# One block for all stages, and padding rows at a fixed place ahead of each expert's rows

## The chip, the core and the metric

One Trainium2 chip, of which the program uses one core. The metric is device time in microseconds (us) of the whole program. TensorE is written PE, its weight loads PEld, VectorE DVE, ScalarE ACT, GpSimd POOL and SyncE SP, as the profile writes them. The profile counts from the first instruction of the profiled execution.

## What is computed

A transformer layer on 2048 tokens of width 256: a layer norm with modulation, windowed attention with 16 heads, a residual, a second layer norm with modulation, a router that picks 4 of 16 experts for each token, the experts, one shared expert, and the last residual. The part that matters here, cut:

```python
h = _layernorm(x) * (1 + cb) + sb
scores = abs(u * silu(g)); probs = softmax(scores)
_, idx = top_k(probs + extra_bias, 4)
w = take_along_axis(1 + probs * extra_scale, idx)
for each expert e:
    y += (silu(h @ Wg[e].T) * (h @ Wu[e].T)) @ Wd[e].T * coeff[:, e]
x = x + gb * (y + silu(h @ Sg.T) * (h @ Su.T) @ Sd.T)
```

## The kernel before

The program has three functions, run in this order: `project_qkv` (queries, keys, values), `attention_and_routing` (16 tiles of 128 tokens, then the router's tail for the last two pairs of tiles), and `experts_and_output` (79 steps of 128 rows for the routed experts, then 16 tiles of the shared expert). Each engine has its instructions in the order in which the code writes them, and engines wait for each other through semaphores. The first two functions write into one block; `experts_and_output` opens a second one. Between two blocks all five engines meet at a barrier (in the profile: L1886).

**Rows for the experts.** Each token's normalised row (288 floats: the row, 16 weights, 16 result places) goes to four places of the scratch tensor `xs_scr` in device memory. Expert e owns the rows from e times `CAP`, and a token's rank among that expert's tokens is its row there. POOL sends 128 tokens at a time by an indirect DMA (`send_rows`, L140), 64 sends in all, each counted on one of four semaphores `disp`. The last two pairs of tiles have 16 sends, which stand at the end of POOL's work in this function.

**Padding.** The experts' steps read 128 rows at once, so behind each expert's last row stand 128 empty rows from the input `pads`. Where they go depends on the counts: DVE makes the table `pad_i` (L1095, L1096), and then `fill_up` (L156) reads a row number and issues one DMA of 128 rows for each expert, 11 on SP and 5 on ACT. `pad_st` counts them.

**The table of steps.** `steps_table` on DVE (L1095 to L1118) makes from the counts, for each of the 79 steps, the row of `xs_scr` where it begins and its expert, and ends with `step_i` (L1118), which SP, ACT and PE read.

**Weights.** ACT issues the load of the weights of experts 8 to 14 into `raw` with four DMAs (L162, L163, semaphore `w_rest`) near the end of attention. Then `split_hi` (L146, L147) rounds the weights of one expert to the high halves, `gu_hi` and `dn_hi`. DVE (`gu_low`, L1687) and POOL (`dn_low`, L1580) subtract them from the weights, which gives the low halves in `lo`, in the place of `raw`. `HI_IN_TAIL` and `HI_AHEAD` say how many experts ACT splits at the end of the router and ahead of the steps (11 and 13); `LO_AHEAD` how many low halves DVE makes ahead of the steps (5, three of them ahead of the first `x_lo`), and `LOW_STEPS` behind which steps it makes the others.

**A step.** SP loads 128 rows (`x_st`, L1476), PE transposes them (L1751), ACT and DVE make a high and a low half of that (`x_hi` L1512, `x_lo` L1635), PE multiplies by the gate and up weights (GU, L105), ACT and DVE apply the gate (L1518, L1647), PE transposes again (L1761), ACT and DVE split (L1525, L1640), PE multiplies by the down weights (YP, L105), DVE scales (L1655), and POOL scatters the 128 results (L1601). SP's first load waits for `pad_st` and for all of `disp`.

SP's last work in `attention_and_routing` is to store the last tile's residual (`keep_x1`, L727), the last pair's normalised rows (`keep_h2`, L734), and its 11 paddings.

Of the kernel before, what the change touches and what calls it, by code (L numbers as in the profile page):

```python
# [38 lines left out]
TB_PAD, TB_COL = 2, 20  # L39
# [5 lines left out]
HI_IN_TAIL, HI_AHEAD, LO_AHEAD = 11, 13, 5  # L45
LOW_STEPS = (0, 1, 3, 4, 5, 7, 8, 9, 11, 12, 13)
# [101 lines left out]


def fill_up(nc, eng, A, T, low, high):  # L150


    for e in range(low, high):
        row = eng.value_load(T["pad_i"][0:1, e:e + 1])
        row = nc.s_assert_within(row, 0, NE * CAP, skip_runtime_bounds_check_because="a count of at most 2048 rows")
        eng.dma_start(T["xs_scr"][bass.ds(row, P), :], A["pads"][e * P:(e + 1) * P, :]).then_inc(T["pad_st"], 16)  # L156
# [424 lines left out]
def attention_and_routing(nc, A, T, ctx, own):  # L581
# [11 lines left out]
    def sem(name):  # L593
        return own.enter_context(nc.semaphore(name))
# [43 lines left out]
    count, steps_c, pad_i, step_i = T["count"], T["steps_c"], T["pad_i"], T["step_i"]  # L638
# [16 lines left out]
    x1_st, h2_st = sems("x1_st", 4), sems("h2_st", 2)  # L655
    r_mm, r_act, r_dve, r_pool, rank_mm, p_dve = [sem(x) for x in ("r_mm", "r_act", "r_dve", "r_pool", "rank_mm", "p_dve")]
    cnt_mm, cnt_cp, tb, col_mm, step_tab = [sem(x) for x in ("cnt_mm", "cnt_cp", "tb", "col_mm", "step_tab")]
# [42 lines left out]
    def _(eng):  # L700
# [75 lines left out]
        keep_x1(LAST, 3)  # L776
        keep_h2(PAIRS - 1, 1)
        eng.wait_ge(tb, TB_PAD)
        fill_up(nc, eng, A, T, 0, 11)
# [7 lines left out]
    def _(eng):  # L787
# [102 lines left out]
        eng.wait_ge(tb, TB_PAD)  # L890
        fill_up(nc, eng, A, T, 11, NE)
# [4 lines left out]
    @block.gpsimd  # L896
    def _(eng):
        eng.nop(nofuse=True).then_inc(r_pool, RP_OPS)
        eng.wait_ge(T["mod_cp"], 4)
        eng.wait_ge(T["e_ld"], 64)  # L900
        eng.wait_ge(T["z_st"], 32)

        for t in range(4):
            r = P * t
            eng.dma_start(T["xs_scr"][NE * CAP + r:NE * CAP + r + P, :], A["spare"][r:r + P, :]).then_inc(disp[t], 16)

        for p in range(2):
            for k in range(2):
                r = PLACES + NE * P + (2 * p + k) * P
                eng.dma_start(T["ys_scr"][r:r + P, :], A["pads"][0:P, 0:D]).then_inc(T["sent"][p], 16)  # L910

        def dispatch(g, j):

            eng.wait_ge(r_pool, RP_OPS * g + 2 * RP_OPS)
            eng.wait_ge(p_dve, P_OPS * g + P_OPS)
            plain(eng)
            send_rows(eng, T, 2 * (g % 2) + j, slots(g).start + j, g % 2)

        def tile(n, t, e, i):
            if isinstance(n, int) and n == 2:  # L920
                eng.wait_ge(st_mm, 8)
                eng.memset(K2[0][VALID:VALID + 1, :, 0:CH].bitcast(F32), 0.0).then_inc(kv_zero, 1)
                eng.wait_ge(kv_zero, 1)
            if t % 2 == 1:
                if runs(n, 3):
                    modulate(eng, e - 1, n // 4 - (t == 1) if n >= 7 else None)
                if runs(n, 5):
                    weights(eng, e - 2, n - 5)
            elif n >= 6:
                dispatch(e - 3, 0)  # L930

                eng.wait_ge(st_mm, 4 * n + 5)
                dispatch(e - 3, 1)

        each_tile(tile)
        for j in range(2):
            dispatch(PAIRS - 3, j)
        weights(eng, PAIRS - 2, TILES - 4)
        for g in (PAIRS - 2, PAIRS - 1):
            for j in range(2):  # L940
                dispatch(g, j)

    @block.vector
    def _(eng):
# [136 lines left out]
        def steps_table():  # L1081
# [3 lines left out]
            n_t, cum, before, shift, pads = [tab[:, i, :] for i in range(5)]  # L1085
# [9 lines left out]
            c.mark(eng.tensor_tensor(pads, e_cap, count[:, :], ALU.add)).wait()  # L1095
            c.mark(eng.tensor_copy(pad_i[:, :], pads))  # L1096
            assert c.k == TB_PAD
# [6 lines left out]
            c.mark(eng.tensor_tensor(before, cum, n_t, ALU.subtract)).wait()  # L1104
            c.mark(eng.scalar_tensor_tensor(out=shift, in0=before, scalar=-float(P), in1=e_cap, op0=ALU.mult, op1=ALU.add))
# [243 lines left out]
def experts_and_output(nc, A, T, out, ctx, own):  # L1349
# [65 lines left out]
    block = ctx.enter_context(nc.Block())  # L1415
# [43 lines left out]
    def _(eng):  # L1459
# [18 lines left out]
        eng.wait_ge(pad_st, 16 * NE)  # L1478
# [28 lines left out]
    def _(eng):  # L1507
# [31 lines left out]

        for s in range(2):  # L1540
            pick(s, s)
# [35 lines left out]
    def _(eng):  # L1577
# [5 lines left out]
        for e in range(3):  # L1583
            dn_low(e)
        load_raw(eng, A, T, NE - 1, NE, w_last)
# [46 lines left out]
    def _(eng):  # L1632
# [57 lines left out]
        for e in range(3):  # L1690
            gu_low(e)
        x_lo(0, 0)
        x_lo(1, 1)
        for e in range(3, LO_AHEAD):
            gu_low(e)
# [50 lines left out]
    def _(eng):  # L1746
# [50 lines left out]

        transpose_x(0, 0, 1)
# [43 lines left out]
def program(nc, A, out):  # L1842
    with ExitStack() as keep:
# [5 lines left out]
        for name, shape, dt in (("ident", [P, P], F32), ("iota_e", [P, 2, NE], F32), ("gb", [P, D], F32), ("count", [P, NE], F32),  # L1849
                                ("h2", [P, 6, HW], F32), ("ids", [P, TILES], F32),  # L1850
                                ("steps_c", [P, 2 + NE], F32), ("pad_i", [P, NE], I32), ("step_i", [1, 2, P], I32),
# [3 lines left out]
        for name in ("w_first", "w_rest", "pad_st", "w_hi2", "q_spread"):  # L1855
            T[name] = keep.enter_context(nc.semaphore(name))
        T["sent"] = [keep.enter_context(nc.semaphore(f"sent{p}")) for p in range(2)]


        with ExitStack() as last_use:  # L1860
# [25 lines left out]
        with ExitStack() as shared:  # L1886
# [6 lines left out]
            T["block"] = shared.enter_context(nc.Block())  # L1893
# [12 lines left out]
def constants():  # L1906
# [16 lines left out]
    iotas = np.broadcast_to(np.stack([e, e * CAP]), (P, 2, NE))  # L1923
# [55 lines left out]
```

## Time and profile before

| | |
|---|---|
| median of three runs | 601.24 us (599.46 to 602.79) |
| the profiled execution | 604.11 us |
| its span, first to last instruction | 602.3 us |
| PE busy | 512.0 us, 85% of the span |
| DVE busy | 399.5 us, 66% |
| POOL busy | 296.3 us, 49% |
| ACT busy | 280.2 us, 47% |

The page cuts the span into 40 slices of about 15 us, each with a digit for the busy share. A DMA answer of the trace shows, for a stretch, how busy the core's 16 DMA engines are: each queue's packets, megabytes, and the time that its packets took as a share of 16 engines' time in that stretch. Queue q1 is SP's, q10 ACT's, q0 POOL's.

### The profile page before, as it was taken

The page shows a single profiled execution, that of the slowest core. Times are in us where ns is not written, and L with a number is a line of the kernel's source. Part 1 is how long each engine was busy: PE and PEld are TensorE (multiplying, and loading weights), DVE is VectorE, ACT ScalarE, POOL GpSimd, SP SyncE. Part 2 cuts the span into 40 slices and gives each one's busy share as a digit, 9 for nine tenths or more (in the row PEclk, how much of TensorE's full clock was granted, in tenths as well). Part 3 has the DMA queues.
Part 4 walks back from the last instruction along what each step waited for, and adds up shares of the span by engine and source line. Part 5 has one row for each costly group of instructions (what it writes and reads, how often), then busy time and mean ns, then how long its engine had stood idle before and what let it go on. Part 6 is the DMA issues. An engine that isn't in the chain of part 4 may idle for free. (4 is left out here: it accounts for less than half of the span.)

```text
span 602.3 us, 12428 instructions
## 1 busy us (share of the span) xinstructions
PE 512.0 (85%) x3571; PEld 482.5 (80%) x3571; DVE 399.5 (66%) x1153; ACT 280.2 (47%) x734; POOL 296.3 (49%) x330
## 2 busy tenths in 40 slices
PE   1596988899999998999953038899999999999996
PEld 0296987799989898898943027799999999999996
DVE  2687754024667778768677369877777777685465
ACT  1243645323555454634317246455655555663331
POOL 5554660000105446445566669954444444455994
PEclk9887989559999999999965559999999999999999
DMA  7133899138866548462257744333444434445961
GB/s 230 42 122 117 237 315 331 38 95 190 221 149 178 150 134 217 130 173 79 93 179 253 253 132 145 104 116 127 131 131 131 127 123 127 131 152 191 414 237 76
DMA packets 63479, 98.21 MB, mean 163 GB/s; under 512 B 10051, under 2 KB 48706, under 8 KB 62070
## 3 DMA queue, kind: packets, MB, share of 16 engines
q1 hardware_dynamic: 50328, 58.21, 35.1%
q0 software_dynamic: 9136, 32.53, 14.4%
q10 hardware_dynamic: 3950, 6.68, 3.5%
q8 instruction: 31, 0.51, 0.4%
q14 instruction: 34, 0.28, 0.2%
HBM read 60.69 MB, written 40.04 MB: 167 GB/s over the span
## 5 line engine op out<-in xcount | busy, mean ns | idle before, releaser
L1601 POOL DMA_INDIRECT ys_scr<-h,ids_st x59 | 60.9, 1032 | 67.5 <-DVE h L1655 63.3
L140 POOL DMA_INDIRECT xs_scr<-h,slot_u x64 | 62.6, 979 | 54.3 <-PE TB L1210 26.8
L105 PE MATMUL GU<-gu_hi,xT 128*128 x316 | 83.8, 347 | 1.9 <-DVE xT L1635 1.9
L832 ACT ACTIVATE prob<-TB 128x512 f32<-128x512 f32 x64 | 38.2, 597 | 74.6 <-PE TB L1210 73.9
L1220 PE MATMUL O<-raw,prob 128*128 128x99 f32 x512 | 71.6, 290 | 0.0
L105 PE MATMUL YP<-dn_hi,aT 88*128 x316 | 67.0, 304 | 4.6 <-DVE aT L1640 3.8
L1525 ACT ACTIVATE aT<-HT 88x256 fp32r<-88x256 f32 (+1 forms) x95 | 37.8, 399 | 66.0 <-PE HT L1761 66.0
L1220 PEld LDWEIGHTS O<-raw,prob 128*128 128x128 f32 x512 | 67.0, 206 | 0.0
L1647 DVE TENSOR_TENSOR h_act<-GU,g_act 128x176 f32<-128x176 f32 (+1 forms) x95 | 35.2, 370 | 47.8 <-ACT g_act L1518 47.7
L105 PEld LDWEIGHTS YP<-dn_hi,aT 88*128 88x128 f32 x316 | 47.6, 188 | 11.3 <-issue 7.8
L953 DVE TENSOR_REDUCE neg_m<-SB 128x4 f32<-128x512 f32 x64 | 42.3, 686 | 18.6 <-PE SB L1198 18.2
L105 PEld LDWEIGHTS GU<-gu_hi,xT 128*128 128x128 f32 x316 | 51.9, 191 | 2.5 <-issue 2.4
L1640 DVE TENSOR_TENSOR aT<-HT,aT 88x256 fp32r<-88x256 f32 (+1 forms) x95 | 42.0, 442 | 15.5 <-ACT aT L1525 6.4
L1518 ACT ACTIVATE g_act<-GU 128x176 f32<-128x176 f32 (+1 forms) x95 | 32.4, 341 | 42.5 <-PE GU L105 42.4
L105 PE MATMUL GU<-lo,xT 128*128 x158 | 51.4, 325 | 0.0
L1751 PE MATMUL XT<-ident,x_st 128*128 128x128 f32 x190 | 37.2, 278 | 15.8 <-DMA x_st<-xs_scr 15.7
L1210 PEld LDWEIGHTS TB<-gu_hi,dn_hi 97*128 97x128 f32 x256 | 42.5, 209 | 3.2
L105 PE MATMUL QB<-gu_hi 128*128 128x256 f32 (+1 forms) x192 | 36.2, 355 | 10.1 <-DVE gu_hi L456 6.8
L105 PE MATMUL YP<-lo,aT 88*128 x158 | 44.2, 280 | 0.0
L1198 PEld LDWEIGHTS SB<-dn_hi,gu_hi 97*128 97x128 f32 x256 | 41.6, 204 | 3.2
L105 PEld LDWEIGHTS QB<-gu_hi 128*128 128x128 f32 x192 | 34.2, 231 | 10.9 <-DVE gu_hi L456 7.2
L1751 PEld LDWEIGHTS XT<-ident,x_st 128*128 128x128 f32 x190 | 26.6, 143 | 19.4 <-DMA x_st<-xs_scr 16.6
(223 smaller groups left out, 1280.4 us busy)
## 6 DMA issues: line engine op xcount, KB each, us to landing
x_st<-xs_scr SPq DMA_DIRECT2D x79, 144.0 KB
dn_hi<-k_scr SPq DMA_DIRECT2D x48, 192.0 KB, 3.7
planes<-ys_scr POOLq DMA_DIRECT2D x8, 1024.0 KB, 17.0
k_scr<-raw SPq DMA_DIRECT2D x8, 768.0 KB, 6.3
dn_hi<-q_scr SPq DMA_DIRECT2D x24, 256.0 KB, 4.4
q_scr<-raw SPq DMA_DIRECT2D x8, 512.0 KB, 3.9
raw<-in_egu SPq DMA_DIRECT2D x8, 352.0 KB
raw<-in_x SPq DMA_DIRECT2D x36, 64.0 KB, 3.9
```

What stands on the lines that cost most here:

```text
L105: mm = eng.matmul(out, a, b, start=(i + j == 0), stop=(i == len(pairs) - 1 and j == 2))
L140: eng.indirect_dma_start(T["xs_scr"], bass.IndirectOffsetOnAxis(ap=T["slot_u"][:, par, t % 2, k:k + 1], axis=0), T["h2"][:, row, :], None) ...
L832: eng.activation(prob[:, q, :], TB[q % 2][:, :], ACT.Exp, scale=SCALE).then_inc(exp_done, 1)
L953: eng.tensor_reduce(neg_m[:, p2, 4 * q:4 * q + 4], SB[q % 2][:, :].rearrange("p (h x) -> p h x", h=4), AX.X, ALU.max, negate=True).then_in ...
L1198: mm = eng.matmul(bank[:, hh * P:(hh + 1) * P], queries(t, 4 * q + hh), keys(par, 4 * q + hh, j), start=False, stop=True, skip_group_check ...
L1210: mm = eng.matmul(bank[:, hh * P:(hh + 1) * P], keys(par, 4 * q + hh, j), queries(t, 4 * q + hh), start=False, stop=True, skip_group_check ...
L1220: mm = eng.matmul(O[:, head // 8, at:at + WIDE * VC], prob[:, q, hh * P:(hh + 1) * P], VW[:, bass.ds(HEADS * n + head, WIDE), :].rearrange ...
L1525: eng.activation(aT[0:rows, p2, 0, 0:k, :], HT[p2][0:rows, 0:k * P].rearrange("p (k x) -> p k x", k=k), ACT.Copy).then_inc(aT_hi, 1)
L1601: eng.indirect_dma_start(ys, bass.IndirectOffsetOnAxis(ap=ids_st[:, r:r + 1].bitcast(U32), axis=0), results(r % 8), None).then_inc(sent[q] ...
L1640: eng.tensor_tensor(aT[0:rows, p2, 1, 0:k, :], HT[p2][0:rows, 0:k * P].rearrange("p (k x) -> p k x", k=k), aT[0:rows, p2, 0, 0:k, :].bitca ...
L1647: eng.tensor_tensor(h_act[:, p2, 0:width], up, g_act[:, p2, 0:width], ALU.mult).then_inc(gated, 1)
L1751: mm = eng.transpose(XT[t % 2][:, k * P:(k + 1) * P], x_st[:, t, k * P:(k + 1) * P], ident[:, :])
```

## The change

The diff without the parts that only pass names on:

```diff
-TB_PAD, TB_COL = 2, 20
+TB_COL = 18
+PADS = 8
-HI_IN_TAIL, HI_AHEAD, LO_AHEAD = 11, 13, 5
-LOW_STEPS = (0, 1, 3, 4, 5, 7, 8, 9, 11, 12, 13)
+HI_IN_TAIL, HI_AHEAD, LO_AHEAD = 11, 13, 6
+LOW_STEPS = (0, 1, 2, 3, 5, 6, 8, 9, 11, 12)
...
-def fill_up(nc, eng, A, T, low, high):
-    for e in range(low, high):
-        row = eng.value_load(T["pad_i"][0:1, e:e + 1])
...
-        eng.dma_start(T["xs_scr"][bass.ds(row, P), :], A["pads"][e * P:(e + 1) * P, :]).then_inc(T["pad_st"], 16)
...
         keep_x1(LAST, 3)
+        for i in range(PADS):
+            at = slice(i * NE // PADS, (i + 1) * NE // PADS)
+            eng.dma_start(T["xs_scr"][0:NE * CAP, :].rearrange("(e r) d -> e r d", e=NE)[at, 0:P, :],
+                          A["pads"].rearrange("(e r) d -> e r d", e=NE)[at]).then_inc(T["pad_st"], 16)
         keep_h2(PAIRS - 1, 1)
-        eng.wait_ge(tb, TB_PAD)
-        fill_up(nc, eng, A, T, 0, 11)
...
             split_hi(eng, T, e)
-        eng.wait_ge(tb, TB_PAD)
-        fill_up(nc, eng, A, T, 11, NE)
         eng.wait_ge(T["w_rest"], 64)
...
             for j in range(2):
                 dispatch(g, j)
+        eng.nop(nofuse=True).then_inc(T["all_sent"], 1)
...
-            c.mark(eng.tensor_tensor(pads, e_cap, count[:, :], ALU.add)).wait()
-            c.mark(eng.tensor_copy(pad_i[:, :], pads))
-            assert c.k == TB_PAD
+            c.mark(eng.tensor_tensor(ends, e_cap, count[:, :], ALU.add))
...
-            c.mark(eng.tensor_tensor(before, cum, n_t, ALU.subtract)).wait()
-            c.mark(eng.scalar_tensor_tensor(out=shift, in0=before, scalar=-float(P), in1=e_cap, op0=ALU.mult, op1=ALU.add))
+            c.mark(eng.scalar_tensor_tensor(out=shift, in0=cum, scalar=-float(P), in1=ends, op0=ALU.mult, op1=ALU.add))
...
-    block = ctx.enter_context(nc.Block())
+    block = T["block"]
...
-        eng.wait_ge(pad_st, 16 * NE)
+        eng.wait_ge(T["step_tab"], 1)
+        eng.wait_ge(pad_st, 16 * PADS)
...
         for e in range(3):
             dn_low(e)
+        eng.wait_ge(T["cnt_cp"], 1)
+        for t in range(4):
+            eng.wait_ge(T["x1_st"][t], 32 * (TILES // 4) + 32)
         load_raw(eng, A, T, NE - 1, NE, w_last)
...
-        for e in range(3):
+        eng.wait_ge(T["all_sent"], 1)
+        for e in range(LO_AHEAD):
             gu_low(e)
         x_lo(0, 0)
         x_lo(1, 1)
-        for e in range(3, LO_AHEAD):
-            gu_low(e)
...
-    iotas = np.broadcast_to(np.stack([e, e * CAP]), (P, 2, NE))
+    iotas = np.broadcast_to(np.stack([e, e * CAP + P]), (P, 2, NE))
```

ACT's picks and PE's first transpose also wait for `step_tab` now. Expert e's rows begin 128 rows later, at e times `CAP` plus 128; the 128 rows ahead of them are the empty ones, and the expert's windows are counted back from its last row. The empty rows no longer depend on the counts.

SP, from the end of attention to the first rows for the experts (x_scr and h_scr hold the last residual and the last normalised rows, x_st receives 128 rows for a step). Before, with 9 more of the three rows of one padding left out at "...":

```order
189 L727 DMA x_scr<-raw 64x256 [waits res_done]
190 L727 DMA x_scr<-raw 64x256
191 L734 DMA h_scr<-h 64x2x256 [waits h2_ready]
192 L734 DMA h_scr<-h 64x2x256
193 L154 TENSOR_LOAD pad_i [waits tb]
194 L156 ISA
195 L156 DMA xs_scr<-in_pads 16x2304
...
226 L1886 UNCONDITIONAL_BRANCH [waits h2_st1,disp1,x1_st1,x1_st2,disp0,x1_st3,h2_st0,x1_st0]
227 L1458 UNCONDITIONAL_BRANCH [waits barrier_Pool_Activation_PE_DVE_SP_release]
228 L1428 TENSOR_LOAD step_i [waits disp2,disp1,disp3,disp0,pad_st]
229 L1476 ISA
230 L1476 DMA x_st<-xs_scr 128x288
```

And now:

```order
189 L721 DMA x_scr<-raw 64x256 [waits res_done]
190 L721 DMA x_scr<-raw 64x256
191 L773 DMA xs_scr<-in_pads 2x3x12288 x8
192 L728 DMA h_scr<-h 64x2x256 [waits h2_ready]
193 L728 DMA h_scr<-h 64x2x256
194 L1450 UNCONDITIONAL_BRANCH [waits h2_st1,disp1,x1_st1,x1_st2,disp0,x1_st3,h2_st0,x1_st0]
195 L1420 TENSOR_LOAD step_i [waits disp1,disp2,disp0,disp3,pad_st,step_tab]
196 L1468 ISA
197 L1468 DMA x_st<-xs_scr 128x288
```

The paddings stand ahead of the last normalised rows, wait for nothing but SP's turn, and have another shape: 16 pieces of 2304 floats in each of 11 DMAs (and 5 more on ACT) became 2 experts by 3 pieces of 12288 floats in each of 8 DMAs. The barrier is gone.

ACT, from the last high halves of the first eight experts to the first rows (xT is the transposed step). Before, with the other four paddings left out at "...":

```order
255 L147 ACTIVATE dn_hi<-raw 88x512
256 L154 TENSOR_LOAD pad_i [waits tb]
257 L156 ISA
258 L156 DMA xs_scr<-in_pads 16x2304
...
271 L146 ACTIVATE gu_hi<-raw 128x704 [waits w_rest]
272 L147 ACTIVATE dn_hi<-raw 88x512
...
277 L1886 UNCONDITIONAL_BRANCH
278 L1506 UNCONDITIONAL_BRANCH [waits barrier_Pool_Activation_PE_DVE_SP_release]
...
283 L1512 ACTIVATE xT<-XT 128x256 [waits xt_mm] x2
```

And now:

```order
255 L148 ACTIVATE dn_hi<-raw 88x512
256 L147 ACTIVATE gu_hi<-raw 128x704 [waits w_rest]
257 L148 ACTIVATE dn_hi<-raw 88x512
...
262 L1499 UNCONDITIONAL_BRANCH
...
267 L1505 ACTIVATE xT<-XT 128x256 [waits xt_mm] x2
```

ACT waits for the weights of experts 8 to 14 right behind the eighth expert. As before, five experts' high halves stand between that wait and the first `x_hi`.

DVE, from the end of the table to the first gate. Before:

```order
691 L1118 CAST step_i<-TB 1x256 [waits col_mm]
692 L1886 UNCONDITIONAL_BRANCH
693 L1631 UNCONDITIONAL_BRANCH [waits barrier_Pool_Activation_PE_DVE_SP_release]
694 L1689 MEMSET h_act 128x2x32
695 L1687 TENSOR_TENSOR lo<-raw,gu_hi 128x704 [waits w_hi2] x3
696 L1635 TENSOR_TENSOR xT<-XT,xT 128x256 [waits xT_hi2] x2
697 L1687 TENSOR_TENSOR lo<-raw,gu_hi 128x704 [waits w_hi2] x2
698 L1647 TENSOR_TENSOR h_act<-GU,g_act 128x176 [waits silu]
```

And now:

```order
689 L1110 CAST step_i<-TB 1x256 [waits col_mm]
690 L1628 UNCONDITIONAL_BRANCH
691 L1686 MEMSET h_act 128x2x32
692 L1684 TENSOR_TENSOR lo<-raw,gu_hi 128x704 [waits w_hi2,all_sent]
693 L1684 TENSOR_TENSOR lo<-raw,gu_hi 128x704 [waits w_hi2] x5
694 L1632 TENSOR_TENSOR xT<-XT,xT 128x256 [waits xT_hi2] x2
695 L1644 TENSOR_TENSOR h_act<-GU,g_act 128x176 [waits silu]
```

All six low halves made ahead now stand before the first `x_lo`, and they wait for POOL's last send in place of the barrier.

## Rows read from the trace of the kernel before

**Rows 1.** The page: PE's busy tenths in 40 slices, and its granted clock.
```profile
PE   1596988899999998999953038899999999999996
PEclk9887989559999999999965559999999999999999
```
**Rows 2.** Timeline, router's tail to first step: start, us, engine, line, operation [idle before].
```profile
308.35 0.39 ACTq L162 DMA_DIRECT2D raw<-in_egu  x1
...
311.42 1.22 SPq L727 DMA_DIRECT2D x_scr<-raw  x2
...
333.93 12.39 SPq L156 DMA_DIRECT2D xs_scr<-in_pads  x11
...
338.52 0.41 DVE L1118 CAST step_i<-TB 1x256 int32<-1x256 f32 x1 [1.10 <-PE TB L1345]
...
343.68 0.96 POOL L140 DMA_INDIRECT xs_scr<-h,slot_u  x1 [0.30 <-issue]
...
351.72 2.06 SPq L1476 DMA_DIRECT2D x_st<-xs_scr  x3
```
**Rows 3.** Waits between 325 and 360 us: us in total, times, longest.
```profile
PE XT L1751 <- DMA x_st<-xs_scr: 15.7, 2, 15.4
DVE h_act L1689 <- PEq L1886: 12.3, 1, 12.3
```
**Rows 4.** Timeline of the first steps, 345 to 400 us.
```profile
351.24 5.69 DVE L1687 TENSOR_TENSOR lo<-raw,gu_hi 128x704 fp32r<-128x704 f32 x3
...
351.85 0.61 ACT L147 ACTIVATE dn_hi<-raw 88x512 fp32r<-88x512 f32 x1
352.37 0.77 ACT L146 ACTIVATE gu_hi<-raw 128x704 fp32r<-128x704 f32 x1
...
353.86 0.69 PE L1751 MATMUL XT<-ident,x_st 128*128 128x128 f32 x2 [15.37 <-DMA x_st<-xs_scr]
354.58 0.38 ACT L1512 ACTIVATE xT<-XT 128x256 fp32r<-128x256 f32 x1 [0.92 <-PE XT L1751]
...
356.85 0.74 DVE L1635 TENSOR_TENSOR xT<-XT,xT 128x256 fp32r<-128x256 f32 x2
...
357.40 0.95 PE L105 MATMUL GU<-gu_hi,xT 128*128 x2 [1.86 <-DVE xT L1635]
357.52 3.17 DVE L1687 TENSOR_TENSOR lo<-raw,gu_hi 128x704 fp32r<-128x704 f32 x2
...
359.56 0.32 ACT L1518 ACTIVATE g_act<-GU 128x176 f32<-128x176 f32 x1 [1.42 <-PE GU L105]
...
360.61 0.33 DVE L1647 TENSOR_TENSOR h_act<-GU,g_act 128x176 f32<-128x176 f32 x1
```
**Rows 5.** DMA queues, 311 to 313 us: packets, MB, share of 16 engines.
```profile
q10 hardware_dynamic: 262, 0.74, 100.2%
```
**Rows 6.** The same, 324 to 326.2 us.
```profile
q10 hardware_dynamic: 199, 0.40, 65.2%
```
**Rows 7.** The same, 19.03 to 19.75 us.
```profile
q1 hardware_dynamic: 22, 0.02, 6.9%
```
**Rows 8.** The same, 562 to 566 us.
```profile
q0 software_dynamic: 264, 1.53, 92.5%
```
**Rows 9.** The same, 333.9 to 347.8 us (paddings and the last sends).
```profile
q1 hardware_dynamic: 343, 1.62, 34.2%
q0 software_dynamic: 470, 1.43, 27.6%
```
**Rows 10.** The same, 308 to 334 us (weights of experts 8 to 14, sends, stores).
```profile
q10 hardware_dynamic: 1566, 3.78, 44.3%
q0 software_dynamic: 688, 2.14, 22.4%
```
**Rows 11.** DMA issues of the whole span: count, KB each, median us to landing.
```profile
xs_scr<-in_pads SPq DMA_DIRECT2D x11, 144.0 KB
xs_scr<-h,slot_u POOLq DMA_INDIRECT x64, 3.9
```

More of the change, by code:

```diff
@@ L147, in split_hi @@
     eng.activation(T["dn_hi"][0:FH, e, :], T["raw"][0:FH, e, W_GU:W_EXP], ACT.Copy).then_inc(T["w_hi2"], 1)
-def fill_up(nc, eng, A, T, low, high):
-    for e in range(low, high):
-        row = eng.value_load(T["pad_i"][0:1, e:e + 1])
-        row = nc.s_assert_within(row, 0, NE * CAP, skip_runtime_bounds_check_because="a count of at most 2048 rows")
-        eng.dma_start(T["xs_scr"][bass.ds(row, P), :], A["pads"][e * P:(e + 1) * P, :]).then_inc(T["pad_st"], 16)
 def load_raw(eng, A, T, low, high, loaded):
@@ L637, in attention_and_routing @@
     h2, slot_u, disp = T["h2"], T["slot_u"], T["disp"]
-    count, steps_c, pad_i, step_i = T["count"], T["steps_c"], T["pad_i"], T["step_i"]
+    count, steps_c, step_i = T["count"], T["steps_c"], T["step_i"]
     X, Y = pb("X", [P, 512]), pb("Y", [P, 512])
@@ L655, in attention_and_routing @@
     x1_st, h2_st = sems("x1_st", 4), sems("h2_st", 2)
+    T["x1_st"] = x1_st
     r_mm, r_act, r_dve, r_pool, rank_mm, p_dve = [sem(x) for x in ("r_mm", "r_act", "r_dve", "r_pool", "rank_mm", "p_dve")]
-    cnt_mm, cnt_cp, tb, col_mm, step_tab = [sem(x) for x in ("cnt_mm", "cnt_cp", "tb", "col_mm", "step_tab")]
+    cnt_mm, tb, col_mm = [sem(x) for x in ("cnt_mm", "tb", "col_mm")]
+    cnt_cp, step_tab = T["cnt_cp"], T["step_tab"]
     block = T["block"]
@@ L1084, in steps_table @@
             c = Chain(eng, tb, 0)
-            n_t, cum, before, shift, pads = [tab[:, i, :] for i in range(5)]
+            n_t, cum, ends, shift = [tab[:, i, :] for i in range(4)]
             part, nothing, j128 = steps_c[:, 0:1], steps_c[:, 1:2], steps_c[:, 2:2 + NE]
@@ L1538, in pick @@
             eng.activation(ids_st[:, r:r + 1], x_st[:, r % 4, bass.ds(IDS + entry, 1)].bitcast(I32), ACT.Copy).then_inc(picked, 1)
+        eng.wait_ge(T["step_tab"], 1)
         for s in range(2):
@@ L1796, in load_entry @@
             return step_entry(eng, 1, s, NE - 1)
+        eng.wait_ge(T["step_tab"], 1)
         transpose_x(0, 0, 1)
@@ L1850, in program @@
                                 ("h2", [P, 6, HW], F32), ("ids", [P, TILES], F32),
-                                ("steps_c", [P, 2 + NE], F32), ("pad_i", [P, NE], I32), ("step_i", [1, 2, P], I32),
+                                ("steps_c", [P, 2 + NE], F32), ("step_i", [1, 2, P], I32),
                                 ("slot_u", [P, 2, 2, TOPK], U32)):
@@ L1854, in program @@
         T["disp"] = [keep.enter_context(nc.semaphore(f"disp{t}")) for t in range(4)]
-        for name in ("w_first", "w_rest", "pad_st", "w_hi2", "q_spread"):
+        for name in ("w_first", "w_rest", "pad_st", "w_hi2", "q_spread", "step_tab", "cnt_cp", "all_sent"):
             T[name] = keep.enter_context(nc.semaphore(name))
         T["sent"] = [keep.enter_context(nc.semaphore(f"sent{p}")) for p in range(2)]
+        whole = keep.enter_context(ExitStack())
+        T["block"] = whole.enter_context(nc.Block())
         with ExitStack() as last_use:
@@ L1892, in program @@
             T["MM"].append(shared.enter_context(nc.sbuf_tensor("MM_1", [MASKS + 1, HEADS * P], F32R)))
-            T["block"] = shared.enter_context(nc.Block())
             with ExitStack() as ctx:
```

## The prediction

> **What bounds the kernel now.** I read the page's slices first. PE is busy for nine tenths nearly everywhere, except at the start and in four slices between about 316 and 361 us, the seam between the router's tail and the experts; there the granted clock is at 0.5, the lower of its two levels, 1.2 of 2.4 GHz [rows 1]. The change touches that seam alone, so its price is read there: by how much does the first product of step 0 move, which starts at 357.40 us [rows 4].
>
> The timeline of the seam, read backwards, says what it waits for. GU waits for `x_lo`, 356.85, and that stood behind three low halves on DVE which began at 351.24, right behind the barrier [rows 4]. The rows themselves were loaded from 351.72 on [rows 2], transposed at 353.86, and rounded by ACT at 354.58 [rows 4]: DVE was the last of these. Ahead of the barrier, POOL's last of 16 sends is issued until 343.68 + 0.96 = 344.64, and SP's eleven paddings until 333.93 + 12.39 = 346.32 [rows 2]. DVE waited 12.3 us at the barrier, and PE 15.4 us for the first rows [rows 3]. So the change takes away what bounds the start of step 0. What comes next is the question, and I look at each thing the first rows need: paddings, sends, the table, ACT's high halves.
>
> **The change part by part.**
>
> *Barrier, table, ACT's paddings.* Without the barrier DVE begins its low halves at 344.64 in place of 351.24. The table loses two instructions on its chain, a few tenths ahead of 338.52 [rows 2]; SP, ACT and PE wait for it now, but it is 5 us ahead of the last send. ACT has 5 DMAs less. These are worth nothing unless the first rows come early.
>
> *DVE's six low halves.* Beside POOL's `dn_low` three took 5.69 us, and two behind them 3.17 [rows 4]. Six: 5.69 + 3 x 1.58 = 10.4 us, so until 355.1 from 344.64; if the rows come later than that, they are hidden.
>
> *The paddings.* They no longer wait for the counts: SP issues them behind the last residual store, 311.42 + 1.22 = 312.64 [rows 2]; with one more microsecond to the first packet, an estimate of half of the 2.1 us from a load's issue at 351.72 to its use at 353.86 [rows 2, 4], they flow from 313.6. The bytes are the same, 16 x 147,456 B (the 144.0 KB of [rows 11]) = 2.36 MB. Their shape is not: 2 outer rows by 3 pieces of 49,152 B, where before each had 16 outer rows. What that does can be read from other transfers. From 311 to 313 us ACT's queue loads 128-row weights alone, and its packets fill 100.2% of 16 engines [rows 5]. From 324 to 326.2 the same queue has only 88-row loads left, and it has work for 65.2% of 16 engines, 10.4, which fits 11, the largest number up to 16 that divides 88 [rows 6]. At 19 us, behind a load of 127 rows in SP's queue (the masks), one engine alone is still busy: 6.9% of 16, 1.1 engines [rows 7]; 127 has no such divisor but 1. So the outer rows set how many engines take part, and I expect 2 outer rows to give **2 engines**, with 1.18 MB each.
>
> The Trainium skill says the same for any shape ("DMA: Bandwidth & Descriptors", section "Why a DMA increments its semaphore by 16 and not by 1"): the slowest dimension that is not 1 is taken on both sides, the engine count is the largest number up to 16 that divides both, and on queues such as SP's these are the lowest-numbered engines, so that all eight transfers would share the same two. The trace agrees with the divisor by its 65.2% and 100.2%; that the engines are the same two each time no row here shows.
>
> An engine's speed: the fastest row is 1.53 MB in 92.5% of 16 x 4 us, 25.8 GB/s [rows 8]; the weights ran at 0.74 MB / 32 us = 23.1 [rows 5], the old paddings at 1.62 MB in 34.2% of 16 x 13.9 us, 21.3 [rows 9]. So 1.18 MB takes 45.7 to 55.4 us on an engine. I take 47 us, near the fast end, because only two engines pull.
>
> These two engines also carry their share of everything else. Per engine from 308 to 334 us that is 44.3% x 26 = 11.5 us of weights and 5.8 us of sends [rows 10], and 27.6% x 13.9 = 3.8 us of sends after that [rows 9]; without the some 3.5 us of weights ahead of 313.6 it is about 17.5 us. The two engines are through with all of it at 313.6 + 47 + 17.5 = **378**, in place of 344.64 + 3.9 = 348.5, when the last send has landed now [rows 2, 11].
>
> *What stands last.* SP's first load needs every padding and every send; ACT's high halves of experts 8 to 12, which stand ahead of `x_hi`, need all four weight DMAs, issued from 308.35 on [rows 2] and so caught on the same engines. All of these have a share on the two engines, and one of them ends at about 378. If the weights are last, ACT needs five pairs of 0.77 + 0.61, 6.9 us [rows 4], then 0.38 for `x_hi`, 0.4 for `x_lo` and gaps: GU at 386. If the paddings are last, the load needs 353.86 - 351.72 = 2.1 us to the transpose, this and `x_hi` 1.1 (to 354.58 + 0.38), `x_lo` and gaps 0.6: GU at 382. I take the middle, 384: +26.6 against 357.40.
>
> On this the skill has a rule too (same page, "Queues, rings and completion order"): an engine goes round its queues packet by packet. With packets of 48 KB against rows of 2 or 3 KB the weights would get one small packet for each large one and end last; by it the sum would lie at the 386 end. No row of this case has such large packets.
>
> *Behind the start.* Between GU and the first gate two low halves (3.17 us) stood on DVE; the gate's input was ready at 359.88, and it ran at 360.61 [rows 4]: 0.7 us come back. One low half fewer stands inside the steps, between nothing and its 1.6 us; I take 0.7. The clock begins at its lower level as before, since PE idled before either start. Sum: 26.6 - 1.4 = **+25**.
>
> Waits that are added: `all_sent` on DVE has the six low halves queued behind it; `cnt_cp` and `x1_st` on POOL have the last expert's weights. Both have 20 us to spare before 378. `keep_h2` on SP lies behind the paddings; its rows are read by the shared expert, far later.
>
> Profiled execution: 604.1 + 25 = 629. The median lies 2.9 us lower, so **626**.
>
> **The rivals.**
>
> *The paddings use six engines or all (2 x 3 pieces).* Then each has 0.39 MB or less, 18.5 us at the slowest, and they are hidden behind the sends, which end at 344.64 + 3.9 = 348.5 at the latest [rows 2, 11]. DVE is last: six low halves until 355.1, first `x_lo` 355.5, GU at 355.8, 1.6 earlier than now, and 1.4 behind the start: -3, **598**; if DVE's whole start of 6.6 us came through, 594.6. For it: the three pieces are separate. Against it: 88 rows use at most 11 engines, though there each row could go anywhere.
>
> *Two engines, but the paddings delay nothing else.* They end at 313.6 + 45.7 = 359.3, the sends and weights with their own speed; GU 3.8 us later at 363.1, +5.7 - 1.4 = +4.3: **606**. It would need packets of other queues to pass in gaps that the rows don't show: in 311 to 313 the share is 100.2%, so packets on an engine run one at a time.
>
> *Slow end of the forecast.* Paddings at 21.3 GB/s, 55.4 us, and weights last: 378 + 8.4 + 8 = 394, 37 later, and 1.4 back: **637**.
>
> **How the numbers follow.** Two engines with everything in line: 0.79, from 612 to 637. Paddings alone in line, about 606: 0.07. Six engines or more, 594 to 599: 0.12. A part too small to tell: 0.02. About 0.5%, 3 us, is what a measurement of this kernel can tell from no change. So slower 0.86, same 0.02, faster 0.12. The range runs from 608 to 638: it leaves out the faster rival and the lowest cases, some 0.18.
>
> **What would show it.** In the profile after: q1 keeping 12 to 13% of 16 engines busy (two of them) from 314 to past 360 us; PE's first transpose of the experts waiting for its rows until some 375 to 380 us; ACT idle ahead of the ninth expert's high halves; DVE's six low halves done long before. If instead paddings' packets end by 340 and GU stands near 356, the engine count is wrong. If two engines show and GU comes before 370, the sharing between queues is what I mis-sized.

## The result, and the profile after

| | before | after |
|---|---|---|
| median, 10 runs each | 601.18 us (599.20 to 603.33) | 627.32 us (617.45 to 629.33) |
| ratio | | 1.0375, 95% interval 1.0321 to 1.0428 |
| the profiled execution | 604.11 us | 626.55 us |
| its span | 602.3 us | 624.7 us |
| last residual store to the first GU of step 0 | 311.42 to 357.40, 46.0 us | 308.20 to 379.66, 71.5 us |
| first GU to the end of the span | 244.9 us | 245.0 us |

The changed kernel is slower by 26.1 us in the medians, 19 to 26 us by the interval. All of it is the seam: from the last residual store to the first GU 25.5 us are added, behind it 0.1. The store itself came 3.2 us earlier in this execution, which is no effect of the change: with the same code ahead of it, it comes between 306.1 and 316.9 us in the runs below. So I count from that store in every run. Some executions are granted the higher clock for longer and are some 10 us shorter (about 591 us in place of 601 for the kernel before); a ratio is formed from the faster executions alone, and where it came to be formed between the two kinds (the runs e5 to e10), I give medians and the seam's own times, and claim nothing below 1% from them.

The 0.1 us behind the seam are two differences that nearly cancel. DVE's last instruction, in before and in after:

```profile
599.44 0.42 DVE L1668 TENSOR_TENSOR to_add<-YP,planes 128x256 f32<-128x256 f32 x1 [1.38 <-PE YP L105]
```
```profile
620.91 0.42 DVE L1665 TENSOR_TENSOR to_add<-YP,planes 128x256 f32<-128x256 f32 x1 [1.42 <-PE YP L106]
```

It starts 242.04 us behind GU in before and 241.25 in after, so the work up to it is 0.8 us faster. From it to the end of the span, the close of the program, 2.9 us pass in before and 3.8 in after. The close takes 2.9 us in both kernels with two blocks (before and e8 below) and 3.6 to 4.4 in all twelve runs with one block, so it goes with the block; what makes it longer isn't shown. In the table of experiments, 0.7 to 1.6 us of the "GU to end" of every run with one block come from this longer close.

The page of after: PE's busy tenths and its granted clock in 40 slices, against [rows 1]. The hole has three slices of zero in place of one, and the clock stays at its lower level for longer.

```profile
PE   2497986999999989999530007899999999999996
PEclk9798997569999999999755556999999999999999
```

The timeline of the seam in after (start, us, engine, line, operation, idle before), against [rows 2, 4].

```profile
308.20 1.21 SPq L721 DMA_DIRECT2D x_scr<-raw  x2
...
309.46 5.47 SPq L773 DMA_DIRECT2D xs_scr<-in_pads  x8
...
339.71 0.17 DVE L1073 CAST slot_u<-pk 128x8 uint32<-128x8 f32 x1 [10.40 <-DMA xs_scr<-h,slot_u]
...
340.65 0.96 POOL L141 DMA_INDIRECT xs_scr<-h,slot_u  x1 [9.15 <-issue]
...
345.61 0.41 DVE L1110 CAST step_i<-TB 1x256 int32<-1x256 f32 x1 [1.11 <-PE TB L1337]
...
346.03 4.82 DVE L1684 TENSOR_TENSOR lo<-raw,gu_hi 128x704 fp32r<-128x704 f32 x6
346.98 4.71 POOL L141 DMA_INDIRECT xs_scr<-h,slot_u  x1 [0.30 <-issue]
...
353.26 0.96 POOL L141 DMA_INDIRECT xs_scr<-h,slot_u  x1 [0.30 <-issue]
...
372.69 0.79 ACT L147 ACTIVATE gu_hi<-raw 128x704 fp32r<-128x704 f32 x1 [44.53 <-DMA raw<-in_ed]
...
373.64 36.77 SPq L1468 DMA_DIRECT2D x_st<-xs_scr  x17
...
377.32 1.09 PE L1747 MATMUL XT<-ident,x_st 128*128 128x128 f32 x4 [31.75 <-DMA x_st<-xs_scr]
...
378.70 0.63 ACT L1505 ACTIVATE xT<-XT 128x256 fp32r<-128x256 f32 x2
379.09 0.76 DVE L1632 TENSOR_TENSOR xT<-XT,xT 128x256 fp32r<-128x256 f32 x2 [28.24 <-ACT xT L1505]
...
379.66 0.95 PE L106 MATMUL GU<-gu_hi,xT 128*128 x2 [1.25 <-DVE xT L1632]
```

Read it backwards. `x_hi` on ACT comes right behind five pairs of high halves that began at 372.69, after ACT had waited 44.5 us for the weights of experts 8 to 14. The rows were transposed at 377.32, a moment before ACT was free. Further up there is a second effect: DVE could not write the last pair's slots before 339.71, because sends of an earlier pair, which still read the same place, had not landed; POOL's last eight sends stood still for 9.15 us. And a third: one send took 4.71 us, 0.96 otherwise, while DVE made its six low halves.

What SP waited for between 310 and 380 us in after (us in total, times, longest):

```profile
SPq L779 <- DMA h_scr<-h: 54.2, 1, 54.2
...
SPq L1473 <- DMA xs_scr<-h,slot_u: 1.3, 1, 1.3
```

The DMA queues of after (packets, MB, share of 16 engines) from 314 to 364 us:

```profile
q1 hardware_dynamic: 389, 2.64, 12.8%
```

And from 340 to 350 us, when nothing but paddings, weights and sends was left:

```profile
q0 software_dynamic: 221, 0.68, 17.6%
q1 hardware_dynamic: 11, 0.44, 10.2%
q10 hardware_dynamic: 11, 0.03, 0.8%
```

Two engines are 12.5% of 16. SP's queue held just that for 50 us, so the eight transfers shared the same two engines. 0.44 MB in 10.2% of 16 x 10 us, 16.3 us, is 27.0 GB/s on an engine. The last two rows are the heart of it: 11 packets in SP's queue and 11 packets of weights. The trace's packets show what these are: nine pieces of paddings of 49,152 B, 1.82 us each, and two packets of 4 B, such as follow every third piece on an engine; and 11 rows of 2,816 B, 0.11 us each. The engines took the two queues in turn, one packet each.

### The profile page after: what moved, and what is told of

Read it like the earlier page. It is cut to its first block, busy times and chain, and to the rows that moved or that the text cites. A ratio compares the mean times of both kernels' runs of the same rounds, so it can differ in the third digit from the quotient of the medians.

```text
span 624.7 us, 12361 instructions
## 1 busy us (share of the span) xinstructions
PE 508.3 (81%) x3571; PEld 479.6 (77%) x3571; DVE 393.7 (63%) x1151; ACT 280.3 (45%) x734; POOL 295.4 (47%) x330
## 4 chain that ended last, share of the span: by engine, by line
PE 61%; DVE 18%; another core or an unknown queue 7%; issue 5%; ACT 4%; DMA 2%; SPq 1%; ACTq 1%; POOL 0%; DVEq 0%; POOLq 0%
PE GU L106 16%; PE YP L106 12%; PE O L1212 8%; PE HT L1757 3%; PE XT L1747 3%; PE TB L1202 3%; PE SB L1190 3%; PE TB L1200 2%; PE QB L106 2%; DVE neg_m L948 2%; PE Y L106 2%; PE SB L1187 2%; PE X L106 2%; DVE ln_nw L117 1%
## 5 line engine op out<-in xcount | busy, mean ns | idle before, releaser
L141 POOL DMA_INDIRECT xs_scr<-h,slot_u x64 | 66.3, 1036 | 63.6 <-PE TB L1202 26.8
L828 ACT ACTIVATE prob<-TB 128x512 f32<-128x512 f32 x64 | 38.2, 597 | 74.3 <-PE TB L1202 73.5
L1632 DVE TENSOR_TENSOR xT<-XT,xT 128x256 fp32r<-128x256 f32 x95 | 39.9, 421 | 29.0 <-ACT xT L1505 28.6
L106 PE MATMUL YP<-lo,aT 88*128 x158 | 44.4, 281 | 0.0
L1598 POOL DMA_INDIRECT ys_scr<-y_st,ids_st x20 | 21.0, 1048 | 44.8 <-DVE y_st L1652 41.2
```

Of the source, the lines that this page charges most:

```text
L106: mm = eng.matmul(out, a, b, start=(i + j == 0), stop=(i == len(pairs) - 1 and j == 2))
L141: eng.indirect_dma_start(T["xs_scr"], bass.IndirectOffsetOnAxis(ap=T["slot_u"][:, par, t % 2, k:k + 1], axis=0), T["h2"][:, row, :], None) ...
L828: eng.activation(prob[:, q, :], TB[q % 2][:, :], ACT.Exp, scale=SCALE).then_inc(exp_done, 1)
L1598: eng.indirect_dma_start(ys, bass.IndirectOffsetOnAxis(ap=ids_st[:, r:r + 1].bitcast(U32), axis=0), results(r % 8), None).then_inc(sent[q] ...
L1632: eng.tensor_tensor(xT[:, p2, 1, :, :], XT[p2][:, 0:D].rearrange("p (k x) -> p k x", k=KD), xT[:, p2, 0, :, :].bitcast(F32), ALU.subtract) ...
```

## The experiments

Each line counts from the last residual store to the first GU of step 0, and from there to the end of the span; the medians are of the same chip.

| run | store to GU | GU to end | median | median of before |
|---|---|---|---|---|
| before | 46.0 | 244.9 | | |
| after | 71.5 | 245.0 | 627.32 | 601.18 |
| e1, 16 paddings | 44.0 | 245.9 | 601.33 | 601.65 |
| e2, one padding | 44.4 | 247.4 | 603.93 | 601.65 |
| e3, four paddings | 52.1 | 245.9 | 609.28 | 601.65 |
| e4, small packets | 74.3 | 245.3 | 630.82 | 601.65 |
| e5, true signal | 47.4 | 244.8 | 603.38 | 600.93 |
| e6, POOL held | 40.0 | 251.5 | 603.14 | 600.93 |
| e7, weights late | 40.0 | 252.9 | 604.05 | 600.93 |
| e8, two blocks | 45.9 | 247.1 | 601.75 | 600.93 |
| e9, split low halves | 40.0 | 250.5 | 600.80 | 602.20 |
| e10, the same, 16 paddings | 39.4 | 251.3 | 601.19 | 602.20 |
| e11, dn_low spread | 39.5 | 247.6 | 599.30 | 601.14 |
| e12, two by two | 39.4 | 250.8 | 598.98 | 601.45 |

**How many engines.** My theory: 2 outer rows give two engines, and the two engines are the whole loss. The rivals: the place of the paddings, the size of their packets, or the low halves. Three runs change the number of paddings alone, and with it the outer rows of each (16 paddings are 16 pieces of 9,216 B each; four are 4 x 3 pieces of 49,152 B; one is 16 x 3 of these).

e1:
```diff
-PADS = 8
+PADS = 16
```


> The changed kernel with 16 paddings of one expert each in place of 8 of two: each is then one stretch of 147,456 B in 16 pieces of 9,216 B. Theory (the number of outer rows sets the number of DMA engines, and two engines with 1.18 MB each are the whole loss): the paddings use all 16 engines, no single packet stands long, the ninth expert's high halves come before 340 us, and the first GU stands at 352 to 355 us of the trace instead of 379.7; 598 to 601 us. It doesn't come lower, because DVE's six low halves run in the middle of POOL's last sends and hold one of them for some 4.7 us, as in the changed kernel. Rival (the loss lies in the place of the paddings ahead of the last rows, or in the six low halves and their wait): still 620 to 628.

e2:
```diff
-PADS = 8
+PADS = 1
```


> One padding of all 16 experts: 16 outer rows by 3 pieces of 49,152 B, the same 48 pieces of the same size as in the changed kernel. Theory (engine count): the pieces go to 16 engines, three to each, and are over some 7 us after their start, by 323 us; time as the run with 16 paddings, 598 to 601 us. Rival (large packets starve the small ones, on however many engines): some of the loss stays, over 606 us.

e3:
```diff
-PADS = 8
+PADS = 4
```


> Four paddings of four experts: 4 outer rows. Theory: four engines, 12 pieces of 49,152 B on each, at the 2.1 us from one to the next that the changed kernel shows: 25 us, until 340 us, then some 7 us for what these engines still owe to the weights and the sends, 347 us; ACT's five pairs of high halves 6 us; GU at 353 to 356 us, and the sends of the last pair again somewhat late. 599 to 604 us, so nearly all of the loss gone: the loss is no straight line in the number of engines, since some 30 us of paddings are hidden. Rival (time of the paddings goes by bytes, not by engines): 620 to 628.

e1 came to a ratio of 1.0015 (0.9989 to 1.0041), e2 to 1.0047 (1.0011 to 1.0083): with 16 engines all but 0 to 5 us of the loss is gone, at the same place in SP's queue, and in e2 with the same 48 pieces of 49,152 B. Their medians, 601.33 and 603.93 us, are a little above the 598 to 601 that I had expected for both. So neither place nor size of the packets costs it by itself. Four engines show as four in SP's queue in e3, from 315 to 335 us:

```profile
q1 hardware_dynamic: 400, 2.13, 25.6%
```

But e3 came to 609.28 us, ratio 1.0120 (1.0041 to 1.0199), where I had expected 599 to 604. ACT was through with its high halves by 358 us; the sends were late. Timeline of e3:

```profile
341.32 0.17 DVE L1073 CAST slot_u<-pk 128x8 uint32<-128x8 f32 x1 [10.28 <-DMA xs_scr<-h,slot_u]
...
342.26 0.96 POOL L141 DMA_INDIRECT xs_scr<-h,slot_u  x1 [9.02 <-issue]
```

With half the paddings on each engine the earlier pair's sends still landed 10 us late, and here nothing hid it: the last of 16 sends was issued at 354.87, and SP's first load followed at 358.14. The second effect in after's timeline is a cost of its own, some 8 us where it is not covered.

e1 gives the price of the third as well. Its timeline:

```profile
316.86 1.26 SPq L721 DMA_DIRECT2D x_scr<-raw  x2
...
343.92 4.82 DVE L1684 TENSOR_TENSOR lo<-raw,gu_hi 128x704 fp32r<-128x704 f32 x6
344.03 5.55 POOL L141 DMA_INDIRECT xs_scr<-h,slot_u  x1 [0.31 <-issue]
...
360.87 0.95 PE L106 MATMUL GU<-gu_hi,xT 128*128 x2
```

DVE begins before `all_sent` can mean what its name says: one send is held for 5.55 us and four more come behind it.

**Who ends last.** The same two outer rows, but in small packets.

e4:
```diff
-            eng.dma_start(T["xs_scr"][0:NE * CAP, :].rearrange("(e r) d -> e r d", e=NE)[at, 0:P, :],
-                          A["pads"].rearrange("(e r) d -> e r d", e=NE)[at]).then_inc(T["pad_st"], 16)
+            to, of = [x.rearrange("e (a b r) d -> e a b (r d)", a=8, b=2) for x in ...]
+            for b in range(2):
+                eng.dma_start(to[:, :, b], of[:, :, b]).then_inc(T["pad_st"], 16)
...
-        eng.wait_ge(pad_st, 16 * PADS)
+        eng.wait_ge(pad_st, 32 * PADS)
```


> Two outer rows as in the changed kernel, but pieces of 9,216 B in place of 49,152 (16 paddings of 2 x 8 pieces). Theory (the two engines' sum of work sets the end, and the order of the queues only who ends last): still 12 to 13 percent of 16 engines for SP's queue; the sends and weights get their turn sooner, so that ACT's high halves and POOL's last eight sends no longer wait, and the paddings end last at about 372 to 375 us; GU at 376 to 381; 620 to 629 us. Rival (it is the size of the packets that keeps the others waiting, and it would be well with small ones): 598 to 606 us.

630.82 us, ratio 1.0488 (1.0395 to 1.0582), a little above the 620 to 629 that I had expected. Timeline of e4:

```profile
346.63 0.79 ACT L147 ACTIVATE gu_hi<-raw 128x704 fp32r<-128x704 f32 x1 [17.73 <-DMA raw<-in_ed]
...
379.35 2.85 SPq L1471 DMA_DIRECT2D x_st<-xs_scr  x4
```

What SP waited for in e4 from 310 to 382 us:

```profile
SPq L782 <- DMA h_scr<-h: 25.0, 1, 25.0
```

The weights came 27 us earlier than in after, counted from the store, POOL's last eight sends no longer stood still, and yet the first GU was 2.8 us later: now SP is last, held by the paddings and by the store of `keep_h2`, which stands behind them in SP's queue. In these two runs the sum of work on two engines sets the end, within 2.8 us; the size of a packet says who is kept waiting.

**The signal.** Theory: the empty instruction that raises `all_sent` ran while sends before it still waited for POOL. In e5 POOL's memset of `h_act`, which DVE did before, is the signal.

e5 (upon e2):
```diff
-        eng.nop(nofuse=True).then_inc(T["all_sent"], 1)
...
+        eng.memset(h_act[:, :, SH_I:SH_K * P], 0.0).then_inc(h_zero, 1)
         for e in range(3):
             dn_low(e)
...
-        eng.memset(h_act[:, :, SH_I:SH_K * P], 0.0).then_inc(h_zero, 1)
-        eng.wait_ge(T["all_sent"], 1)
+        eng.wait_ge(h_zero, 1)
```


> One padding transfer, and the signal that lets DVE start its six low halves is given by POOL's memset behind the last send (the memset that clears h_act, moved from DVE to POOL) in place of an empty instruction. Theory (the empty instruction ran in POOL's queue ahead of sends that were still waiting for the engine, so DVE's low halves ran into them and held one send for 4.7 to 5.6 us): all 16 sends now come every 1.27 us and end some 33.3 us after the last residual store, as in the kernel before. But DVE's six low halves then share the time with POOL's dn_low, 1.9 us each at first, some 10.4 us: x_lo is late, GU at 44 to 45 us after the store, against 44.4 in the run with one padding. 599 to 604 us. Rival (the long send has another cause): a send of over 4 us stays.

e6 (upon e5):
```diff
         eng.memset(h_act[:, :, SH_I:SH_K * P], 0.0).then_inc(h_zero, 1)
+        eng.wait_ge(gu_lo, LO_AHEAD)
         for e in range(3):
             dn_low(e)
```


> As e5, and POOL's dn_low wait for DVE's six low halves. Theory: DVE has the time alone, 0.80 us each, done 38.5 us after the last residual store; the first rows are loaded at 35.6, transposed at 37.9, GU at 39.5 to 40.5, some 4.5 us earlier than in the run with one padding: 596 to 599 us. Rival (the rows' landing or ACT is late as well, so the gain goes to another wait): GU at 42 or later, no faster than e2.

In both all 16 sends came without a break, none over 1.06 us: the long send was the signal's fault. But in e5 DVE's six low halves then met POOL's:

```profile
344.00 3.70 POOL L1573 TENSOR_TENSOR lo<-raw,dn_hi 88x512 fp32r<-88x512 f32 x3
344.09 13.71 DVE L1684 TENSOR_TENSOR lo<-raw,gu_hi 128x704 fp32r<-128x704 f32 x6 [5.90 <-POOL h_act L1576]
```

13.7 us in place of the 10.4 that I had worked out, and the first GU 47.4 us after the store. With POOL held (e6) it came at 40.0, as expected, and then the next wait took it back: GU to the end was 251.5 us, 6.6 more than before, of which the longer close is 1.0. The largest waits of PE behind the start in e6, from 348 to 365 us:

```profile
PE YP L106 <- POOL lo L1573: 5.8, 1, 5.8
POOL lo L1573 <- DVE lo L1685: 5.0, 1, 5.0
```

e7 (upon e6) moves four loads of weights on POOL's queue, which take DMA engines at the first steps:
```diff
+        for e in range(3, FIRST):
+            dn_low(e)
         eng.wait_ge(T["cnt_cp"], 1)
...
         eng.dma_start(sdn_raw[:, :, :], A["sd"]).then_inc(sdn_ld, 16)
-        for e in range(3, FIRST):
-            dn_low(e)
```


> As e6, and POOL's loads of the last expert's and the shared expert's weights stand behind all eight dn_low instead of behind three. In the run with one padding PE waited 2.1 us for the rows of step 3, while these loads of 1.6 MB were under way. Theory: that wait goes and nothing else: 0 to 2 us faster than e6. Rival (the wait belongs to SP's loads themselves): the same as e6.

It gave 252.9 us from GU to the end, more than e6. The theory fell: ACT then waited 6.0 us for the last expert's weights. From 345 to 372 us in e7:

```profile
ACT gu_hi L147 <- DMA raw<-in_ed: 6.0, 1, 6.0
```

**What the block is worth.** e8 is the kernel before with the static paddings of e2, and otherwise only with what else the change did to the table and to the waits.

e8 (upon e2):
```diff
-    block = T["block"]
+    block = ctx.enter_context(nc.Block())
...
+        whole.close()
         place.close()
...
-        for e in range(LO_AHEAD):
+        for e in range(3):
             gu_low(e)
         x_lo(0, 0)
         x_lo(1, 1)
+        for e in range(3, LO_AHEAD):
+            gu_low(e)
```
(with `LO_AHEAD` 5 and the `LOW_STEPS` of before)

> One padding transfer of the changed kernel at its place, but two blocks with the barrier between them, and the low halves as in the kernel before (five ahead, three of them ahead of the first x_lo). This is the kernel before with only its paddings changed. Theory (the barrier, and not SP's eleven paddings, was what held the first rows): GU at 44.5 to 47 us after the last residual store, where the kernel before had 46.0; 599 to 603 us, no difference from the kernel before. So the block alone would be worth the difference to the run with one padding, 0 to 2 us. Rival (the paddings' issue on SP was the last at the barrier): GU at 42 to 43, 597 to 598 us.

The first GU came 45.9 us after the store, as before with its sixteen dynamic paddings (46.0). So SP's paddings were not what the barrier waited for, and the block with its low halves is worth 1.5 us at the seam (44.4 in e2), none of it in the median. The 1.5 us are what is left when the early signal has cost one send 4.6 us in e2: e9 below, with one block, the low halves of e8, the true signal and POOL held, has its first GU 5.9 us ahead of e8.

**A version that gains.** The first rows can come 6 us earlier (e6); what takes it back are POOL's and DVE's subtractions beside the first steps.

e9 (upon e5) and e10 (the same with `PADS = 16`): the low halves as in e8, and
```diff
         eng.memset(h_act[:, :, SH_I:SH_K * P], 0.0).then_inc(h_zero, 1)
+        eng.wait_ge(gu_lo, 3)
         for e in range(3):
             dn_low(e)
```


> One padding transfer, the true signal of e5, and the low halves as in the kernel before (three of five ahead of the first x_lo, two behind it), with POOL's first three dn_low held until DVE's three are done. Theory (in e6 the first GU came at 40.0 us after the store, and 6 us were given back behind it because all of POOL's dn_low stood behind six low halves and then held DVE and PE up): DVE's three take 2.4 us, POOL's three the next 3.8, both over by 40 us; GU again at 39.8 to 40.8 us after the last residual store, and from there to the end 245 to 247 us as in the kernel before: 595 to 598 us, against some 601 of the kernel before. Rival (POOL's and DVE's low halves are the bound behind the start, wherever they stand): the gain is given back again, GU to the end 249 us or more, 600 to 604 us.

> The same with 16 paddings of one expert each. Theory: the same first GU, 39.8 to 40.8 us after the store. The run with 16 paddings showed 245.9 us from GU to the end where the one with one padding showed 247.4, with less waiting for the rows of the fourth step; if that belongs to the paddings, this is 1 to 2 us faster than e9, 594 to 597 us; if not, the same as e9.

Both had the early first GU, and both gave most of it back at the first gate. Timeline of e9:

```profile
349.73 0.95 PE L106 MATMUL GU<-gu_hi,xT 128*128 x2 [0.16 <-DVE xT L1633]
350.37 7.21 DVE L1685 TENSOR_TENSOR lo<-raw,gu_hi 128x704 fp32r<-128x704 f32 x2
...
351.87 6.83 POOL L1573 TENSOR_TENSOR lo<-raw,dn_hi 88x512 fp32r<-88x512 f32 x5
...
357.50 0.33 DVE L1645 TENSOR_TENSOR h_act<-GU,g_act 128x176 f32<-128x176 f32 x1
```

Two low halves of 0.8 us took 7.2, since the second stood through most of POOL's row of five, and the first gate (h_act) came 7.8 us behind GU where the kernel before has 3.2. While PE waited 3.9 us for it, the granted clock fell again to its lower level (0.50 from 356.70 to 363.50 us), but the delay didn't grow by it: the sixth gate is 20.3 us behind GU where the kernel before has 15.6, hardly later than the first. The rival was right, and e10's 16 paddings did not bring the 1.5 us by which e1 is faster than e2 behind GU. In e11 there is no such row, in e12 rows of two.

e11 (upon e10):
```diff
-        for e in range(3, FIRST):
-            dn_low(e)
+        dn_low(3)
...
-            if isinstance(s, int) and FIRST + s < NE:
-                dn_low(FIRST + s)
+            if isinstance(s, int) and 4 + s < NE:
+                dn_low(4 + s)
```


> As e10, and POOL's dn_low spread out: four ahead of the steps, then one behind each of the first twelve scatters, where before eight stood ahead of the steps (five of them in a row beside the first steps). In e9 and e10 the first GU came at 39.4 to 40.0 us after the last residual store, but then one of DVE's low halves took 5.73 us beside POOL's row of dn_low, the third step came 4.6 us late, and all was given back. Theory (DVE's and POOL's subtractions of these tiles go one at a time, and DVE's waits until POOL's row is through): without the row DVE's low halves take at most 2 us, steps run as in the kernel before, GU to the end 244 to 246.5 us, first GU again at 39.4 to 40.5: 6 us faster than the kernel before, 594 to 597 us. Rival (something else holds the third step, the rows' loads beside the last weights): GU to the end 249 us or more, 600 to 602 us.

e12 (upon e11):
```diff
-            if isinstance(s, int) and 4 + s < NE:
-                dn_low(4 + s)
+            for e in range(4 + s + min(s, 4), min(5 + s + min(s + 1, 4), NE)):
+                dn_low(e)
```


> As e11, with POOL's dn_low behind the scatters two at a time behind the first four and one behind the next four, so that the last is made behind the eighth step as in the kernel before, not behind the twelfth. In e11 steps 10 to 16 took 1.6 us longer than in the kernel before, where DVE's last low halves stood beside POOL's (1.7 to 1.85 us for one, 0.88 alone). Theory: these 1.6 us come back and the first steps stay as they are: first GU at 39.4 to 40.1 us after the last residual store, GU to the end 245.5 to 247 us; 594 to 598 us, some 5 us below the kernel before. Rival (two dn_low in a row delay the scatters and DVE as the row of five did): GU to the end 248 us or more, 598 to 601 us.

e11 kept part of it: 6.4 us gained at the seam, 2.7 given back behind it (some 1.5 of them in the longer close), median 599.30 against 601.14, ratio 0.9973 (0.9836 to 1.0111). e12 gave back 5.9 (1.5 in the close); its rival was right, two in a row are again a row. Timeline of e12:

```profile
355.73 2.55 POOL L1573 TENSOR_TENSOR lo<-raw,dn_hi 88x512 fp32r<-88x512 f32 x2
...
356.59 2.45 DVE L1684 TENSOR_TENSOR lo<-raw,gu_hi 128x704 fp32r<-128x704 f32 x1
...
359.95 2.53 POOL L1573 TENSOR_TENSOR lo<-raw,dn_hi 88x512 fp32r<-88x512 f32 x2
...
360.26 2.97 DVE L1684 TENSOR_TENSOR lo<-raw,gu_hi 128x704 fp32r<-128x704 f32 x1
```

Its median is 598.98 against 601.45, ratio 0.9962 (0.9907 to 1.0017). Both intervals hold 1: that either version beats the kernel before is not shown.

## The prediction, step by step

**Right: what bounds it, and two engines.** The seam took all of the change. The divisor rule that I read from 128, 88 and 127 rows holds for 2, 4 and 16 outer rows (12.8% and 25.6% of 16 engines in SP's queue; no loss at the seam in e1 and e2). The rule of the Trainium skill ("DMA: Bandwidth & Descriptors", section "Why a DMA increments its semaphore by 16 and not by 1") agrees with all three, and so does its sentence on the lowest-numbered engines: eight transfers on other pairs of engines would have shown far more than 12.8%.

**Right in kind, off in size: the two engines' sum.** I had 25 GB/s for a pulling engine, the trace 27.0. I had everything drained 66.6 us after the store; ACT's weights were there 64.5 us after it (372.69). ACT's rest and the first rows took 7.0 us, against 8 in my case of the weights last. So the first GU came 71.5 us after the store, where I had put 72.6 as a middle between weights last (74.6) and paddings last (70.6). The middle was no case at all: the weights were last, and the last sends, by which SP was held until 373.6, were some 0.7 us ahead of them on the way to GU (transposes from 377.32, 0.66 us for one step's in e1, and `x_hi` at 378.70). The other rule of the Trainium skill that I weighed (same page, section "Queues, rings and completion order": an engine goes round its queues packet by packet) says so, and the 11 packets against 11 agree with it; I should have followed it and corrected the speed instead. e4 shows the other case, SP's own queue last, by packets of 9,216 B.

**Missed: what else hangs on those engines.** I wrote that `all_sent`, and with it the sends, had 20 us to spare, and that the rows of `keep_h2` are read far later. Neither of the two set the time in after, but both came close to it, by ways that I had not seen. The sends of the pair before had landed late, DVE's slots waited for them, and the last send was issued 45.1 us after the store where before it was 32.3. And SP waits for the store of `keep_h2`, which stands behind the paddings on its own queue, ahead of its first load (`h2_st` in line 194 of its order): 54.2 us, over only 1.3 us before the last sends. A sum that names one transfer as the last should list every wait that stands between; e3 is the run in which the forgotten one decided, and my expectation for it was 5 us too low for the same reason.

**Missed: behind the start.** I took 1.4 us off, and 0.1 was added. The first gate did come earlier, 2.5 us behind GU in place of 3.2, the 0.7 that I had, and DVE's last instruction is 0.8 us earlier behind GU; the other 0.7, for one low half fewer in the steps, doesn't show. The 0.9 us by which the close is longer I did not have at all. This and the 1.1 us at the start nearly cancel, so that +25 against a measured +25.6 looks better than its terms.

**Wrong: the price of the rival with more engines.** I had 598 us. The runs with 16 engines gave 601.3 and 603.9. At the seam the rival's time was right by luck: its GU, 355.8, is 44.4 us behind the store, and e1 and e2 have 44.0 and 44.4, but by another path. I let DVE start behind the last send at its cost of 10.4 us beside POOL; in e1 and e2 `all_sent` came with five sends outstanding, DVE was done early, and the sends paid, 4.6 us for one. Behind GU, where I took 1.4 us off, 1.0 and 2.5 were added. The removal of the barrier, which I took for the main gain, brings 1.5 to 2 us at the seam in these runs and nothing in the median.

## What to carry to other kernels

Look at the outermost dimension of a DMA before its bytes: two outer rows are two engines, and everything else that has a share on these two (weights, scatters, stores behind it on the same queue) waits its turn there. A transfer that waits for nothing is not free if it runs beside transfers that are waited for. And when a wait is taken from the start of a stage, list what the engines on both sides will do in the freed time: here 6 us at the start were to be had, and two engines' subtractions beside the first steps took most of them back in every run that had them but e11.

## What the runs showed of the hardware

- **One packet from each queue in turn**, whatever their sizes: in the same 10 us of after, 11 packets of SP's queue, nine of them of 49,152 B, and 11 of 2,816 B of ACT's.
- **DVE's and POOL's subtractions of SBUF tiles run one at a time, and a row holds.** A low half on DVE takes 0.80 us alone (4.82 for six in after), 2.45 to 2.97 beside two of POOL's `dn_low`, and the two in e9 took 7.2 beside five. The Trainium skill ("SBUF — State Buffer", sections "Who interferes with whom" and "Summary: rules for kernel authors") has it that a VectorE instruction with two SBUF inputs contends with a GpSimd one that reads SBUF, and that the later one is blocked until the other has finished. The traces agree on the blocking; here it lasted through a row of several POOL instructions in e9, while in [rows 4] the two engines took turns, 1.9 us for each low half. What decides between the two wasn't tried.
- **DVE's low halves hold a send back too.** POOL's indirect DMA took 4.71 us (after) and 5.55 us (e1) beside six low halves, and 0.96 to 1.06 where DVE waited for a true signal (e5). That it is the same contention isn't shown.
- **An empty instruction on POOL is no mark of what stands before it.** In e1 DVE's low halves, which waited for it, began at 343.92, with the send of 344.03 and four more still to come. A memset on POOL behind the sends, e5, kept the order.
